# Latent attention in a fused eight-stage kernel: fp32r scores in two parts on two row groups

## The chip, the cores and the metric

The kernel runs on one core of a Trainium2 chip. The metric is the device time of one execution in microseconds. Before the change the median of 3 runs is 1394.55 us (1391.93 to 1397.11).

## What is computed

Two layers with eight stages, each adding to the residual `x` of 2048 tokens by 128. Only the first stage is changed, causal latent attention with 16 heads. Per head 8 content and 4 rotated columns make 12:

```python
c_q = x @ W_DQ
Qc = (c_q @ W_UQ).reshape(B, S, N_HEADS, D_H).transpose(0, 2, 1, 3)
Qr = rope((c_q @ W_QR).reshape(B, S, N_HEADS, D_HR).transpose(0, 2, 1, 3))
c_kv = x @ W_DKV
Kc = (c_kv @ W_UK).reshape(B, S, N_HEADS, D_H).transpose(0, 2, 1, 3)
Kr = broadcast(rope((x @ W_KR)[:, None, :, :]))
V = (c_kv @ W_UV).reshape(B, S, N_HEADS, D_H).transpose(0, 2, 1, 3)
Q = concatenate([Qc, Qr]); K = concatenate([Kc, Kr])
scores = clip(einsum('bhqd,bhkd->bhqk', Q, K), -80.0, 80.0)
weights = softmax(where(causal, scores, -inf) / sqrt(12))
attn = einsum('bhqk,bhkd->bhqd', weights, V)
x = x + attn @ W_O
```

## The kernel before, in words

Each engine has one hand-written stream; semaphores order them. Stage 0 runs in this order. SP loads `x` in four blocks of 512 tokens, then the weights (`mla_load`, L289 to L300). The layer norm (`ln_follow`, `ln_gpsimd`, `ln_tensor`, `ln_scalar`) gives `xnT`, the normalised input with features on partitions. `mla_tensor` projects it: L487 and L488 give the columns to be rotated, twice (plain and with neighbours swapped), and the query's latent; DVE multiplies by `cosT` and `sinT` (L417, L419), POOL adds (L338). L493 gives V, which ACT copies into `vpad`, 32 columns per head, which POOL has cleared (L2141).

Queries and keys (L507 to L510) then come in 16 pieces `QK` of 96 rows by 512 tokens. Each piece is split into three bf16 parts: ACT rounds (L390), DVE subtracts (L427), ACT rounds again (L381), POOL subtracts (L344). The parts go to DRAM (`mla_sync.out`, L308) and come back as `stack[g % 2]` (`back`, L322), where one head's 12 rows stand six times under each other: the six products of parts listed in `COMBOS` are thus one matmul over 72 rows, in bf16. `stack[1]` is cleared by POOL (L2151, L2152) inside the loop, after unit (0, 1, 7).

The loop goes over 160 `UNITS` (g, qb, kt): head group g of four heads, query block qb of 512, key tile kt of 128, up to the diagonal, so 4, 8, 12 and 16 units for the four qb, 40 per group. A unit has two halves h of two heads. Per half: PE multiplies (`scores`, L524) into one of three PSUM pairs; ACT takes exp into `pring`, a ring of six (L405); DVE clips (L458); on the four diagonal units of a block POOL masks (L354). Two units later PE multiplies by the values (`values`, L539, fp32, four heads side by side on column groups). A diagonal unit starts at column `first_col` (0, 128, 256, 384), so its exps are narrower. After a block's last unit DVE copies (L437), PE turns (L547), DVE normalises (L443, L446). `prepare` in POOL's stream also places work of the next stage between units: row numbers (L687 to L698), tokens (L702 to L704) and one-hot tables (L710) in group 3.

After the loop PE turns the output (L567), ACT copies it (L409), PE multiplies by W_O (L571), DVE adds to `x` and starts the next layer norm. The decay of a later stage is computed before the loop: `dla_decay_vector` (L1065) and `dla_decay_scalar` (L1050; two exps and a logarithm, which needs another ACT table). `pring`, `parts` and `cosT`/`sinT` share words; so ACT waits for all parts to have left (L396, L397) before the first exp.

## Time and profile before

| | us |
|---|---|
| median of 3 runs | 1394.55 (1391.93 to 1397.11) |
| the profiled execution | 1395.64 |
| its span | 1393.9 |
| PE busy in the span | 1253.7 (90%) |
| DVE busy | 914.6 (66%) |
| ACT busy | 729.0 (52%) |
| POOL busy | 534.5 (38%) |

The span runs from the first to the last instruction. Busy times are sums over eight stages with different limits, so a share says little of one of them; the slices, windows and timelines say more. PEld is PE's weight loading, which runs beside its matmuls. PEclk is the granted share of 2.4 GHz. In a group line the second number after the bar is the mean of one instruction; instructions of one engine overlap a little, so the distance between starts is read from timelines. On PE the end of a matmul is modelled, and the starts are what counts.

### The profile page before, as it was taken

The page shows a single profiled execution, that of the slowest core. Times are in us where ns is not written, and L with a number is a line of the kernel's source. Part 1 is how long each engine was busy: PE and PEld are TensorE (multiplying, and loading weights), DVE is VectorE, ACT ScalarE, POOL GpSimd, SP SyncE. Part 2 cuts the span into 40 slices and gives each one's busy share as a digit, 9 for nine tenths or more (in the row PEclk, how much of TensorE's full clock was granted, in tenths as well). Part 3 has the DMA queues.
Part 4 walks back from the last instruction along what each step waited for, and adds up shares of the span by engine and source line. Part 5 has one row for each costly group of instructions (what it writes and reads, how often), then busy time and mean ns, then how long its engine had stood idle before and what let it go on. Part 6 is the DMA issues. An engine that isn't in the chain of part 4 may idle for free.

```text
span 1393.9 us, 22330 instructions
## 1 busy us (share of the span) xinstructions
PE 1253.7 (90%) x8443; PEld 882.4 (63%) x8443; DVE 914.6 (66%) x2130; ACT 729.0 (52%) x1094; POOL 534.5 (38%) x532
## 2 busy tenths in 40 slices
PE   6468999999975957999999999989997899999998
PEld 3112222222264846878888888867775799987886
DVE  5247777776867785875565757577666366667665
ACT  3457898998913122743334333355555444465554
POOL 6424332227642434432233323245555000045554
PEclk9779999999977987979999999999999899999999
DMA  3745231300010003100000000121100000103200
GB/s 92 140 116 68 28 43 23 47 1 2 0 39 0 1 1 122 43 1 1 2 1 2 1 2 2 34 90 61 61 0 1 1 1 1 62 1 123 69 8 16
DMA packets 22411, 45.56 MB, mean 33 GB/s; under 512 B 4160, under 2 KB 14304, under 8 KB 21472
## 3 DMA queue, kind: packets, MB, share of 16 engines
q1 hardware_dynamic: 22304, 44.13, 12.8%
q8 instruction: 67, 1.10, 0.3%
q14 instruction: 40, 0.33, 0.1%
HBM read 38.22 MB, written 5.90 MB: 32 GB/s over the span
## 4 chain that ended last, share of the span: by engine, by line
PE 73%; DVE 13%; POOL 5%; ACT 3%; issue 3%; SPq 1%; DMA 1%; POOLq 0%; ACTq 0%; DVEq 0%
PE pair L1703 11%; PE pair L539 9%; PE pair L524 7%; PE pair L1864 6%; PE pair L1503 4%; PE pair L2070 4%; PE pair L1535 3%; PE pair L2043 3%; DVE xn L147 2%; PE pair L1577 2%; PE pair L1525 2%; PE pair L1560 2%; PE pair L1565 2%; PE pair L1541 2%; PE pair L2055 2%
## 5 line engine op out<-in xcount | busy, mean ns | idle before, releaser
L405 ACT ACTIVATE arena<-pair 128x1024 f32<-128x1024 f32 (+3 forms) x320 | 263.8, 904 | 36.9 <-PE pair L524 33.1
L458 DVE TENSOR_SCALAR arena<-arena 128x1024 f32<-128x1024 f32 (+3 forms) x320 | 209.2, 669 | 99.8 <-ACT arena L405 95.7
L1703 PE MATMUL pair<-rounded 128*128 128x512 f32 x864 | 222.5, 394 | 0.0
L1774 POOL TENSOR_TENSOR arena<-arena 128x512 f32<-128x512 f32 x128 | 165.4, 1293 | 130.0 <-ACT arena L1713 128.3
L1703 PEld LDWEIGHTS pair<-rounded 128*128 128x128 f32 x864 | 161.8, 189 | 34.3 <-ACT arena L1713 0.2
L524 PE MATMUL pair<-rounded 128*128 128x512 bf16 (+3 forms) x640 | 151.6, 356 | 31.6 <-DMA rounded<-split_parts 23.9
L1730 DVE TENSOR_TENSOR pair<-pair,arena 128x512 f32<-128x512 f32 x144 | 100.3, 697 | 95.3 <-POOL arena L1774 91.1
L539 PE MATMUL pair<-arena 128*32 128x512 f32 (+3 forms) x1280 | 153.6, 552 | 9.7 <-DVE arena L458 4.9
L524 PEld LDWEIGHTS pair<-rounded 128*128 128x128 bf16 x640 | 48.8, 99 | 172.2 <-ACT arena L405 107.1
L354 POOL TENSOR_SCALAR_AFFINE_SELECT arena<-arena 128x256 f32<-128x256 f32 x128 | 64.8, 534 | 202.3 <-DVE arena L458 202.3
L1301 POOL TENSOR_TENSOR arena<-arena 128x512 f32<-128x512 f32 x64 | 80.3, 1287 | 157.5 <-ACT rounded L1334 157.5
L1713 ACT ACTIVATE arena<-pair 128x512 f32<-128x512 f32 x144 | 86.0, 598 | 96.8 <-PE pair L1703 96.1
L1864 PE MATMUL pair<-rounded 128*128 128x512 f32 x432 | 123.7, 396 | 10.7 <-DVE rounded L1735 10.7
L1720 ACT ACTIVATE rounded<-pair 128x512 fp32r<-128x512 f32 x144 | 86.2, 599 | 43.8 <-DVE pair L1730 35.7
L1333 ACT ACTIVATE arena<-pair 128x512 f32<-128x512 f32 x64 | 39.8, 622 | 127.4 <-PE pair L1503 127.4
L1864 PEld LDWEIGHTS pair<-rounded 128*128 128x128 f32 x432 | 80.6, 189 | 32.1 <-DVE rounded L1735 15.8
L1735 DVE TENSOR_TENSOR rounded<-pair,rounded 128x512 fp32r<-128x512 f32 x144 | 97.8, 679 | 0.2
L162 POOL TENSOR_SCALAR ve<-mv 128x4 f32<-128x4 f32 x32 | 7.4, 230 | 229.8 <-DVE mv L141 229.8
L539 PEld LDWEIGHTS pair<-arena 128*32 128x32 f32 x1280 | 26.0, 109 | 69.1 <-issue 50.5
L1414 DVE TENSOR_TENSOR rounded<-pair,rounded 128x512 fp32r<-128x512 f32 x64 | 44.2, 691 | 38.5 <-ACT rounded L1334 38.5
L2070 PE MATMUL pair<-arena 128*128 128x128 f32 x512 | 67.6, 279 | 1.0 <-DVE arena L1972 1.0
L2070 PEld LDWEIGHTS pair<-arena 128*128 128x128 f32 x512 | 62.7, 191 | 3.5 <-DVE arena L1972 1.5
(329 smaller groups left out, 2254.0 us busy)
## 6 DMA issues: line engine op xcount, KB each, us to landing
arena<-combine SPq DMA_DIRECT2D x32, 512.0 KB, 5.3
rounded<-split_parts SPq DMA_DIRECT2D x48, 192.0 KB
split_parts<-arena SPq DMA_DIRECT2D x16, 288.0 KB, 5.4
arena<-in_G_w SPq DMA_DIRECT2D x3, 1152.0 KB, 10.1
x<-in_x SPq DMA_DIRECT2D x4, 256.0 KB, 3.6
arena<-in_C_wqkT SPq DMA_DIRECT2D x1, 1024.0 KB, 4.8
arena<-in_C_wnat SPq DMA_DIRECT2D x1, 1024.0 KB, 4.8
out<-x SPq DMA_DIRECT2D x4, 256.0 KB, 2.3
```

The costliest lines, as they stand in the source:

```text
L405: act.activation(pring[:, m % 6, :, c:NB], pair[m % 3][:, :, c:NB], ACT.Exp, scale=float(1.0 / np.sqrt(np.float32(DQK)))).then_inc(a_exp, 1)
L458: dve.tensor_scalar(pring[:, m % 6, :, c:NB], pring[:, m % 6, :, c:NB], 1.0 / top, top, ALU.max, ALU.min).then_inc(a_clip, 1)
L524: ins = pe.matmul(pair[m % 3][:, i, c:NB], stack[g % 2][1][:, head, P * kt:P * (kt + 1)], stack[g % 2][0][:, head, NB * qb + c:NB * (qb + 1)])
L539: ins = pe.matmul(bank[6 + j % 2][32 * head:32 * head + 32, c:NB], vpad[:, kt, 4 * g + head, :], pring[:, m % 6, head % 2, c:NB], start=(k ...
L1703: ins = pe.matmul(bank[mm % 2] if a == 0 else bank[2 + mm % 4], source[:, GI * e + P * i:GI * e + P * (i + 1)], xr[:, v, NB * b:NB * (b + ...
L1713: act.activation(g_s[:, mm % 3, :], bank[mm % 2], ACT.Silu).then_inc(g_silu, 1)
L1720: act.activation(g_hh[:, mm % 4, 0, :], bank[2 + mm % 4], ACT.Copy).then_inc(g_hi, 1)
L1730: dve.tensor_tensor(bank[2 + mm % 4], bank[2 + mm % 4], g_s[:, mm % 3, :], ALU.mult).then_inc(g_mul, 1)
L1735: dve.tensor_tensor(g_hh[:, mm % 4, 1, :], bank[2 + mm % 4], g_hh[:, mm % 4, 0, :].bitcast(F32), ALU.subtract).then_inc(g_lo, 1)
L1774: pool.tensor_tensor(g_s[:, mm % 3, :], g_s[:, mm % 3, :], weights_of(rep, b)[:, e - 1, :], ALU.mult).then_inc(g_sw, 1)
L1864: ins = pe.matmul(bank[6 + b % 2], source[:, GI * e + P * i:GI * e + P * (i + 1)], g_hh[:, mm % 4, v, :], start=(m == begins[b] and q == 0 ...
L2070: ins = pe.matmul(bank[6 + t % 2][:, 0:P], d_pT[:, i, P * q:P * (q + 1)], d_v[:, 4 * i + q, :], start=(i == 0 and q == 0), stop=(i == 3 an ...
```

## The change

**Parts and stack.** Queries and keys are split into two fp32r parts instead of three bf16 ones. One head's 12 rows stand three times under each other, at rows 0, 12 and 32 of a strip of 64 (`ROWS`, `QPART`, `KPART`), two heads in the 128 rows. `scores` issues the two heads of a half on row groups 0 and 64 (`tile_position`). Diagonal scores start at column 128 at the latest. `parts` has words of its own; `cosT` and `sinT` still share those of `pring`.

**Projections.** Their input `z` has four strips of 32 rows: query and key, rotated and latent. Query and key projections are issued side by side on two row groups (`prepare`). They enter the ring of the three PSUM pairs as items of their own (`RING`, `AHEAD`): "direct" items write the stack of group 0 in place (ACT a scaled pass, DVE the second; four query blocks, before units 0, 1, 6, 13), "rope" items the second half of the rotation (before unit 0), "compact" items make the parts of the other groups (before units 9, 11, 16, 18), which go through DRAM as before. Items of direct and compact take two slots each, the query's and the key's.

**Order.** The layer norm of stage 0 is interleaved with the projections. The clear of `vpad` is split over DVE, POOL and ACT; POOL first fills `cosT` and `sinT`, and SP waits for that before it loads their strips. POOL clears `stack[1]` before its first mask. The row numbers move from unit (0, 2, 11) to (1, 1, 7). Both parts of the decay move behind the attention loop.

The diff, cut to its core:

```diff
-COMBOS = [(0, 0), (0, 1), (1, 0), (0, 2), (2, 0), (1, 1)]
+ROWS = [0, 12, 32]
+QPART, KPART = [0, 0, 1], [0, 1, 0]
...
-        stack = [[rounded.take(4, S, dtype=BF16) for _ in range(2)] for _ in range(2)]
-        parts = arena.take(2, 3, S, dtype=BF16)
-        arena.at -= 3 * S
+        stack = [[rounded.take(2, S) for _ in range(2)] for _ in range(2)]
+        parts = rounded.take(2, 2, 2, NB)
         cosT, sinT = arena.take(S), arena.take(S)
         arena.at -= 2 * S
         pring = arena.take(6, 2, NB)
         resid_words = arena.at
-        resid = arena.take(2, NB)
-        rope1, rope2 = arena.take(2, NB), arena.take(2, NB)
-        arena.at -= 4 * NB
+        ropes = arena.take(2, NB)
...
+        AHEAD = {0: [("direct", 0)] + [("rope", b) for b in range(G)], 1: [("direct", 1)], 6: [("direct", 2)],
+                 13: [("direct", 3)], 9: [("compact", 0)], 11: [("compact", 1)], 16: [("compact", 2)], 18: [("compact", 3)]}
...
+            for j in range(4):
+                sp.dma_start(m_wab[:, j, 64:96], I["WABr"][j % 2, :, 0:32]).then_inc(a_w2, 16)
+            for j in (0, 2):
+                sp.dma_start(m_wab[:, j, 32:64], I["WABr"][0, :, 32:64]).then_inc(a_w2, 16)
+            sp.dma_start(m_w[0:32, 0:CP], I["WQc"][0:32, 0:CP]).then_inc(a_w2, 16)
+            sp.dma_start(m_w[0:32, CP:2 * CP], I["WQc"][32:64, CP:2 * CP]).then_inc(a_w2, 16)
+            sp.dma_start(m_w[32:64, :], I["WQc"][96:P, :]).then_inc(a_w2, 16)
+            sp.dma_start(m_w[64:96, :], I["WKsel"][64:96, :]).then_inc(a_w2, 16)
+            sp.dma_start(m_w[96:P, :], I["WUKc"]).then_inc(a_w2, 16)
+            sp.wait_ge(m_zeroed, 2)
+            for rows in (slice(0, 32), slice(64, 96)):
+                sp.dma_start(cosT[rows, :], I["cosT"][rows, :]).then_inc(a_w2, 16)
+                sp.dma_start(sinT[rows, :], I["sinT"][rows, :]).then_inc(a_w2, 16)
+            sp.dma_start(m_wo, I["WO"]).then_inc(a_wo2, 16)
...
+            def out(c):
+
+                _, side, b = compacts[c]
+                cols = slice(2 * NB * b, 2 * NB * (b + 1))
+                sp.wait_ge(a_clip, place[compacts[c]] + 1)
+                for a in range(2):
+                    sp.dma_start(scratch[side, a, :, :, cols].rearrange("c p n -> p c n"),
+                                 parts[0:CP, c % 2, a].bitcast(BF16)).then_inc(a_parts[c % 2], 16)
...
+            for c in range(len(compacts)):
+                out(c)
+            back(1)
             ffn_load(sp)
-            for g in range(1, 4):
-                back(g)
+            back(2)
+            back(3)
...
+            for b in range(G):
+                pool.wait_ge(a_clip, place[("rope", 0, b)] + 1)
+                rope_add(pool, 1, b)
+            pool.memset(stack[1][0].bitcast(F32), 0.0)
+            pool.memset(stack[1][1].bitcast(F32), 0.0).then_inc(a_zero, 1)
...
+            for m, (kind, n, h) in enumerate(RING):
+                if kind == "rope":
+                    continue
+                act.wait_ge(a_scores, m + 1)
+                if kind == "scores":
+                    _, qb, kt = UNITS[n]
+                    c = first_col(qb, kt)
+                    r = 2 * n + h
+                    if r >= 6:
+                        act.wait_ge(a_pv, (r - 6) // 2 + 1)
+                    elif r == 0:
+                        act.wait_ge(a_clip, place[("rope", 0, G - 1)] + 1)
+                    act.activation(pring[:, r % 6, :, c:NB], pair[m % 3][:, :, c:NB], ACT.Exp,
+                                   scale=float(1.0 / np.sqrt(np.float32(DQK)))).then_inc(a_exp, 1)
+                elif kind == "direct":
+                    act.activation(stack[0][n][:, :, NB * h:NB * (h + 1)], pair[m % 3][:, :, :], ACT.Identity,
+                                   scale=m_sel[:, 2 * n:2 * n + 1]).then_inc(a_exp, 1)
+                else:
+                    c = compacts.index((kind, n, h))
+                    if c >= 2:
+                        act.wait_ge(a_parts[c % 2], 32 * (c // 2))
+                    act.activation(parts[0:CP, c % 2, :, 0, :], pair[m % 3][0:CP, :, :], ACT.Copy).then_inc(a_exp, 1)
...
+            def rope(half, b, home):
+                cols = slice(NB * b, NB * (b + 1))
+                if 4 * half + b >= 2:
+                    dve.wait_ge(a_z, 4 * half + b - 1)
+                dve.tensor_tensor(z[:, half, cols], home[:, 0, :], cosT[:, cols], ALU.mult)
+                return dve.tensor_tensor(ropes[:, b % 2], home[:, 1, :], sinT[:, cols], ALU.mult)
...
+            for m, (kind, n, h) in enumerate(RING):
+                if kind == "rope":
+                    dve.wait_ge(a_scores, m + 1)
+                    rope(1, h, pair[m % 3]).then_inc(a_clip, 1)
+                    continue
+                dve.wait_ge(a_exp, exp_to[m])
+                if kind == "direct":
+                    to = stack[0][n][:, :, NB * h:NB * (h + 1)]
+                    dve.scalar_tensor_tensor(to, pair[m % 3][:, :, :], m_sel[:, 2 * n + 1:2 * n + 2], to.bitcast(F32),
+                                             ALU.mult, ALU.add).then_inc(a_clip, 1)
+                elif kind == "compact":
+                    c = compacts.index((kind, n, h))
+                    dve.tensor_tensor(parts[0:CP, c % 2, :, 1, :], pair[m % 3][0:CP, :, :],
+                                      parts[0:CP, c % 2, :, 0, :].bitcast(F32), ALU.subtract).then_inc(a_clip, 1)
...
+            dla_decay_vector(dve, 0)
+            dla_decay_vector(dve, 1)
...
+            ln_group_tensor(pe, 0, 0)
+            ln_group_tensor(pe, 0, 1)
+            project(0)
+            ln_group_tensor(pe, 0, 2)
+            project(1)
+            ln_group_tensor(pe, 0, 3)
+            project(2)
+            value(0)
+            value(1)
+            project(3)
+            value(2)
+            value(3)
...
+            def free(m):
+                if m < 3:
+                    pe.wait_ge(a_rope, (4, 2, 3)[m])
+                elif RING[m - 3][0] == "scores":
+                    pe.wait_ge(a_exp, exp_to[m - 3])
                 else:
-                    pe.matmul(bank[n % 4][0:CP, :], m_wkc[:, cols], xnT[:, xcol(b)], start=True, stop=False)
-                    pe.matmul(bank[n % 4][0:CP, :], m_wkr[:, cols], zq[:, NB * b:NB * (b + 1)],
-                              start=False, stop=True).then_inc(a_qk, 1)
+                    pe.wait_ge(a_clip, m - 2)
+
+            def twist(m):
+                _, _, b = RING[m]
+                free(m)
+                for a in range(2):
+                    ins = pe.matmul(pair[m % 3][:, a, :], m_wab[:, 2 + a, :], xnT[:, xcol(b)])
+                ins.then_inc(a_scores, 1)
...
+            def prepare(m):
+
+                kind, _, b = RING[m]
+                free(m)
+                free(m + 1)
+                if m == 0:
+                    pe.wait_ge(m_zeroed, 8)
+                pe.wait_ge(a_z, b + 1 if kind == "direct" else G + b + 1)
+                for a in range(2):
+                    for side in range(2):
+                        rows = slice(64 * side, 64 * side + 64)
+                        half, n = (0, P) if kind == "direct" else (a, CP)
+                        w = m_wd if kind == "direct" else m_w
+                        ins = pe.matmul(pair[(m + side) % 3][0:n, a, :], w[rows, n * a:n * (a + 1)],
+                                        z[rows, half, NB * b:NB * (b + 1)], tile_position=(64 * side, 0))
+                        if a == 1:
+                            ins.then_inc(a_scores, 1)
...
+                c = min(first_col(qb, kt), P)
+                if kt == 0 and g == 0:
+                    pe.wait_ge(a_clip, place[("direct", 1, qb)] + 1)
+                if kt == 0 and qb == 0 and g:
+                    pe.wait_ge(a_stack[g % 2], 192 * (g // 2 + g % 2))
                 for h in range(2):
-                    m = 2 * n + h
-                    if m >= 3:
-                        pe.wait_ge(a_exp, m - 2)
+                    m = place[("scores", n, h)]
+                    free(m)
                     for i in range(2):
-                        head = 2 * h + i
-                        ins = pe.matmul(pair[m % 3][:, i, c:NB], stack[g % 2][1][:, head, P * kt:P * (kt + 1)],
-                                        stack[g % 2][0][:, head, NB * qb + c:NB * (qb + 1)])
+                        rows = slice(64 * i, 64 * (i + 1))
+                        ins = pe.matmul(pair[m % 3][:, i, c:NB], stack[g % 2][1][rows, h, P * kt:P * (kt + 1)],
+                                        stack[g % 2][0][rows, h, NB * qb + c:NB * (qb + 1)], tile_position=(64 * i, 0))
...
+                for kind, b in AHEAD.get(n, []):
+                    if kind == "rope":
+                        twist(place[(kind, 0, b)])
+                    else:
+                        prepare(place[(kind, 0, b)])
...
-            pool.memset(vpad, 0.0).then_inc(a_vzero, 1)
-            pool.wait_ge(a_vzero, 1)
+            pool.memset(cosT, 1.0).then_inc(m_zeroed, 1)
+            pool.memset(sinT, 0.0).then_inc(m_zeroed, 1)
+            ln_rstd_group(pool, 0, 0)
+            ln_rstd_group(pool, 0, 1)
+            mla_select_gpsimd(pool)
+            ln_rstd_group(pool, 0, 2)
+            ln_rstd_group(pool, 0, 3)
+            mla_copies_gpsimd(pool)
+            pool.memset(vpad[:, 4:10], 0.0).then_inc(a_vzero, 1)
...
-                if (g, qb, kt) == (0, 1, 7):
-                    for part in range(4):
-                        pool.wait_ge(a_parts[part], 16 * G)
-                    pool.memset(stack[1][0].bitcast(F32), 0.0)
-                    pool.memset(stack[1][1].bitcast(F32), 0.0).then_inc(a_zero, 1)
-                if (g, qb, kt) == (0, 2, 11):
+                if (g, qb, kt) == (1, 1, 7):
...
+            act.activation(vpad[:, 10:16].rearrange("p t (a h) d -> p (t a) (h d)", a=4),
+                           ident[:, :].unsqueeze(1).broadcast_to([P, 24, P]), ACT.Copy, scale=0.0).then_inc(a_vzero, 1)
```

## Rows read from the trace of the kernel before

**Rows 1.** the page's 40 slices; tenths busy, PEclk the granted clock.

```profile
PE   6468999999975957999999999989997899999998
...
ACT  3457898998913122743334333355555444465554
...
PEclk9779999999977987979999999999999899999999
```

**Rows 2.** the chain of waits up to 31 us; columns: start us, us, what.

```profile
17.48 1.11 PE pair L191 x4
...
22.50 0.86 PE pair L488 x2
...
26.81 3.63 PE pair L493 x32
```

**Rows 3.** timeline of ACT, 53 to 81 us; in brackets the idle time before, its releaser.

```profile
53.96 1.28 ACT L1055 ACT_TABLE_LOAD   x1
...
80.71 1.28 ACT L405 ACT_TABLE_LOAD   x1 [25.26 <-DMA split_parts<-arena]
```

**Rows 4.** groups 0, 1, 3; window, us, PE, PEld, DVE, ACT, POOL (count), PEclk, DMA, GB/s.

```profile
82.00:162.50 80.50, 73.63 (x473) 19.52 (x474) 60.05 (x98) 66.04 (x80) 34.22 (x45) 0.91 0.28 40
162.50:235.00 72.50, 71.29 (x498) 19.98 (x496) 54.40 (x104) 65.92 (x80) 19.89 (x36) 1.00 0.26 34
...
307.40:385.20 77.80, 73.36 (x512) 20.30 (x509) 58.49 (x105) 65.92 (x80) 55.07 (x53) 0.98 0.01 1
```

**Rows 5.** timeline of PE, one unit at 214 us.

```profile
214.19 1.04 PE L524 MATMUL pair<-rounded 128*128 128x512 bf16 x4
...
215.15 1.07 PE L539 MATMUL pair<-arena 128*32 128x512 f32 x8
...
216.15 1.04 PE L524 MATMUL pair<-rounded 128*128 128x512 bf16 x4
```

**Rows 6.** timeline of ACT, six full exps in group 0.

```profile
90.14 5.61 ACT L405 ACTIVATE arena<-pair 128x1024 f32<-128x1024 f32 x6 [1.51 <-PE pair L524]
```

**Rows 7.** timeline of PE at 1320 us: fp32r matmuls of 512 columns.

```profile
1320.28 0.85 PE L1864 MATMUL pair<-rounded 128*128 128x512 f32 x3
```

**Rows 8.** groups by form, 720 to 800 us; busy us, mean ns of one.

```profile
L1525 PE MATMUL pair<-arena 128*128 128x128 f32 x64 | 7.8, 275 | 0.0
...
L1518 PE MATMUL pair<-arena 64*128 64x128 f32 x80 | 5.8, 285 | 0.0
```

**Rows 9.** groups by form, 200 to 300 us.

```profile
L405 ACT ACTIVATE arena<-pair 128x1024 f32<-128x1024 f32 x80 | 76.4, 1034 | 5.2 <-PE pair L524 4.3
L458 DVE TENSOR_SCALAR arena<-arena 128x1024 f32<-128x1024 f32 x80 | 56.1, 706 | 21.9 <-ACT arena L405 21.7
...
L405 ACT ACTIVATE arena<-pair 128x256 f32<-128x256 f32 x10 | 3.3, 381 | 2.4 <-PE pair L524 2.4
```

**Rows 10.** DMA issues to 130 us; size, median us to landing.

```profile
split_parts<-arena SPq DMA_DIRECT2D x16, 288.0 KB, 5.4
...
arena<-in_sinT SPq DMA_DIRECT2D x1, 768.0 KB, 9.5
```

**Rows 11.** timeline, 104 to 114 us, POOL and DVE.

```profile
104.32 3.51 POOL L2151 MEMSET rounded<- 128x4096 f32 x1
...
105.23 8.39 DVE L458 TENSOR_SCALAR arena<-arena 128x1024 f32<-128x1024 f32 x4 [1.49 <-ACT arena L405]
```

**Rows 12.** timeline of POOL, group 3.

```profile
314.18 12.52 POOL L710 TENSOR_SCALAR rounded<-arena 128x256 fp32r<-128x256 f32 x8
```

**Rows 13.** timeline, 0 to 32 us, SP's queue and DVE.

```profile
7.71 0.43 SPq L300 DMA_DIRECT2D arena<-in_sinT  x1
...
21.75 0.69 DVE L417 TENSOR_TENSOR arena<-pair,arena 96x512 f32<-96x512 f32 x1 [3.53 <-PE pair L488]
```

**Rows 14.** two windows in which PE is not fully busy; columns as in rows 4.

```profile
1040.00:1050.00 10.00, 8.62 (x39) 6.78 (x38) 8.33 (x21) 4.82 (x9) 5.97 (x6) 1.00 0.00 1
...
320.00:330.00 10.00, 7.83 (x56) 2.44 (x52) 6.45 (x16) 6.76 (x10) 9.03 (x10) 0.92 0.01 2
```

272 lines of the change are left out of this document (121 added, 151 removed).

## The prediction

> **What bounds the kernel now.** I read the page's 40 slices first, 34.8 us each [rows 1]. In slices 1 to 3 TensorE (PE) has 6, 4 and 6 tenths, and its clock is down in 2 and 3. In slices 5 to 11 PE stands at 9 and ScalarE (ACT) at 8 or 9; from slice 12 on ACT is mostly below 6. The change touches only what lies in the first 11 slices, so I look there and leave the rest, from 385 us on, as it is.
>
> Next the chain of waits up to the first exp. The layer norm of stage 0 leaves it at 18.6 us, the projections and the values' product at 30.4 [rows 2]; then comes the three-way split of queries and keys (ACT, VectorE (DVE) and GpSimd (POOL) in turns). From 55.4 on ACT is idle for 25.26 us, until the last of the parts has landed in DRAM [rows 3]. It waits for all parts before its first exp (L396, L397), because `pring`, into which exp writes, shares its words with `parts`. A table load of 1.28 us follows, so the first exp starts at 82.0.
>
> Then the steady part. The attention runs through four groups of 80 exps. Groups 1 and 2 take 72.5 and 72.4 us each, at full clock (1.00, which is 2.4 GHz) [rows 4]. In one unit of 512 queries by 128 keys, the score matmuls start at 214.19, the value matmuls at 215.15, the next scores at 216.15 [rows 5]: 0.96 us of scores and 1.00 us of values, back to back, 1.96 us per unit. ACT needs two exps per unit. Where nothing holds it back, six of them take 5.61 us, of which the last is 1.04 long, so they start (5.61 - 1.04) / 5 = 0.91 us apart [rows 6], 1.82 per unit. PE is the bound, and ACT stands only 0.14 us behind it.
>
> **What the faster scores are worth.** Scores change from bf16 (128 rows, of which 72 are used) to fp32r, two heads at a time on rows 0 to 63 and 64 to 127. In a later stage three fp32r matmuls of 512 columns take 0.85 us with the last at 0.39, so they start 0.23 us apart [rows 7]. Whether two row groups run side by side is shown by L1518: 80 instructions of 64 rows and 128 columns are busy 5.8 us, 0.073 each, while the full-row ones of L1525 need 7.8 / 64 = 0.122 each [rows 8]. So a pair costs about 0.23 us, two pairs 0.46. Today four bf16 matmuls at about 0.215 would be 0.86 and the stretch is 0.96, so about 0.10 goes to the change of tiling; I keep it: 0.56. A PE unit becomes 0.56 + 1.00 = 1.56 us, and ACT with 1.82 is the bound: 0.14 us less per full unit.
>
> The Trainium skill (TensorEngine Tiling (Array Packing), PSUM Bottleneck) says that tiling speeds up TensorE but not the emptying of PSUM, which may become the bound. The sum above says the same in this kernel's numbers: by the faster PE alone a unit would fall by 0.40 us, by the rule only to ACT's pace.
>
> At the diagonal the exps get narrow. By the forms' means, 1034 ns for 1024 elements and 381 for 256, some 0.22 us per step of 256 [rows 9], they start 0.91, 0.69, 0.48 and 0.26 apart, so four diagonal units cost ACT 2 x 2.34 = 4.7. One group is then 24 x 1.82 + 4 x 4.7 = 62.5 us of ACT, against 72.4 now. PE can't follow there: the values run two units behind, so while ACT has narrow work PE still has 1.00 us of wide values per unit. The diff also keeps narrow scores at 384 columns (`min(first_col, P)`), where they were 256 and 128 wide. Walking through a block with 0.56 and 1.00, and the ring of three score buffers, ACT idles about 1.0 us where a block changes, and 1.7 in the short block of four units. That makes 62.5 + 3 x 1.0 + 1.7 = 67.2 per group. Bounds: 64.5 (hardly any idling) and 69.5.
>
> **What moves into the loop.** Instead of the chain before the loop, the first group's stack is made on the spot ("direct", 4 times), the second half of the rotation ("rope", 4 times) stands before unit 0, and the compact parts for groups 1 to 3 ("compact", 4 times) are made between units 9 and 18. Of the direct and compact items two slots stand before the first exp, 14 after it. Each is one 1024-element pass on ACT, 0.93 by [rows 6]: 13.0 us, all on the bound, since ACT has no room left. On PE each pair of items is 8 fp32 instructions of 512 columns; two of them take 0.86 in a row [rows 2], and in row pairs the eight take some 1.7 us, which fits under ACT's 1.86. But their buffer comes free only after the DVE pass, not after ACT's: some 0.6 us for each of seven, 4.0 in all (bounds 1 and 8).
>
> Parts go out through two buffers. The third and fourth item need the DMAs of the first two landed, and there are 3.6 us of exps in between, plus a little. The nearest row has 5.4 us from issue to landing for 288 KB [rows 10], and these are four of 384 KB. I take 2 us at each of the two places, 4.0 (bounds 0 and 9). On SP, `back(1)` and the FFN's loads are queued behind these DMAs, but group 1's stack must land 30 us later, so that is hidden.
>
> **The memsets.** POOL clears `stack[1]` (L2151, L2152) in the middle of group 0 today. They take 3.51 and 3.51, and four DVE clips beside them take 8.39 [rows 11] instead of 4 x 0.71 = 2.8 [rows 9]. After the change the same two stand on POOL behind the eighth rotation add, just as the first exp ends. Queued behind them are POOL's masks of unit 0, and by the row above DVE's clips wait too; PE waits for DVE's pass of the direct item. Group 0's extra over groups 1 and 2 is 80.5 - 72.4 = 8.1 today [rows 4], made of this stall and a cold start. I take 8.5 after (bounds 5 and 12): it moves and does not go. The one-hot tables in group 3 hold the masks back as now: POOL works 12.5 us on eight of them [rows 12], and group 3 has 77.8 - 72.4 = 5.4 over the others [rows 4], some 1.8 of it the drain behind the last exp. I take 6.0.
>
> **The start.** `a_w2` now counts 15 small DMAs. Today the last of eleven weight DMAs is issued at 7.71 [rows 13], the first at 2.91, some 0.47 apart; so the fourth of the fold goes out at 4.4 and the fifteenth behind it at about 11.5. Today's last table lands 9.5 after its issue, with 1.5 MB of tables under way [rows 10]. Now 1.0 MB goes: about 16.5 (bounds 15 and 19.5). The vpad clear, on POOL today, is split over three engines, so the layer norm runs earlier, but PE stands in front of the weights' wait. From 16.5: projections and V with two turned norm groups between them, 13 us (today 18.6 to 30.4, 12 us [rows 2]); direct scores 1.7, to 31.2. Then it is DVE's turn: one ACT pass and two DVE passes (1.2 each: 0.69 for 512 columns [rows 13], of which each overlaps the next a little) to 34.8, four rotations of 1.3 to 40.0. The table load of 1.28 before the first exp goes, since the logarithm that forces it comes after the attention. First exp at 40.0 instead of 82.0: 42.0 us less.
>
> **The tail.** The decay's activations now stand on ACT between the last exp and the copy of the attention output, with their table load of 1.28 [rows 3], and wait for two DVE operations that stand behind DVE's last block; the copies and with them the output matmuls are queued behind. Together some 2.2 us (0.4 + 0.3 + 1.28 + 0.2), of which about 1.2 lie beside PE's four transposes (1.11 in [rows 2]). I add 1.0.
>
> **The sum** on the profiled execution, span 1393.9: the attention was 82.0 to 385.2, 303.2 us. It becomes 4 x 67.2 + 13.0 + 4.0 + 4.0 + 8.5 + 6.0 = 304.3. What scores give back (4 x 5.2 = 20.8) is eaten by the items and their waits. So: -42.0 + 1.1 + 1.0 = -39.9, span 1354.0. The profiled execution lasts 1.7 more than its span (1395.64), so 1355.7, and it is 1.1 over the median of the runs (1394.55). That gives 1354.6, rounded to 1355.
>
> **The rivals.** *Clock (slower).* With ACT as the bound, PE stops for some 0.25 us in each unit. If that lets its clock fall to 1.2 GHz, a unit is 2 x 1.56 = 3.1 us, 1.3 more than ACT's 1.82. The gain of 40 us is gone with 31 of the 160 units, and with half of them cold the kernel would be 64 us slower, about 1459. Against: 1040 to 1050 us has PE busy 8.62 of 10 at clock 1.00; for: 320 to 330 has 7.83 and 0.92, but there PE stood still in one piece [rows 14]. Chance 0.06. The Trainium skill (TensorE: Matmul & The Clock Gate, A second HAM failure mode: psum-queue depth-cycling) describes just this, a PE that idles shortly between groups of matmuls while it cycles through PSUM buffers and whose clock swings. By it the slower time would come out; the windows at 0.8 to 0.9 busy don't agree so far.
>
> *Row groups don't overlap (no change).* A unit's scores are 4 x 0.23 + 0.1 = 1.0, PE stays the bound at 2.0, the widened diagonal adds 2.6 per group, and the seven pairs of items take twice as long: 4 x 75 + 42 = 342 for the attention, 39 more, minus 42 at the start: about 1393. L1518 speaks against it. Chance 0.04.
>
> *Items and waits dearer (less gain).* DVE, POOL or the parts' DMAs at their upper bounds: 4 + 5 + 3.5 + 4 (start) = 16.5 more, about 1371. Chance 0.17. For it: every such wait also empties a ring of three.
>
> *Cheaper (more gain).* Group at 64.5, parts' wait zero: about 1340. Chance 0.10.
>
> **How the numbers follow.** Forecast 1355, chance 0.63, its own range 1344 to 1365. The range for 8 in 10 reaches into the dearer and the cheaper case: 1338 to 1378. About 0.5%, 7 us, is what can be told from no change. Faster takes the forecast, the cheaper and nearly all of the dearer case, 0.89; same the overlap rival, 0.05; slower the clock, 0.06.
>
> **What would show it.** First exp near 40 us, its table load gone. In groups 1 and 2: 80 exps in about 67 us, ACT nearly without idle time in the wide units, the score matmuls starting in pairs, score stretch 0.56. PEclk at 9 in these slices. In group 0 the ACT idle just after the first exps, behind POOL's memsets. A first exp after 45 would say that the start was mis-sized; groups at 72 that the row groups do not overlap; a clock below 0.9 in groups 1 and 2 that the clock rival holds.

## The result, and the profile after

The changed kernel takes 1383.56 us (median of 4 runs, 1382.89 to 1384.36), the kernel before 1395.8 beside it; the recorded ratio is 0.9932, 95% interval 0.9909 to 0.9955. The gain is 12 us by the medians and 6 to 13 us by the interval, where 40 were forecast, and 1383.56 lies above the range (1338 to 1378). The profiled run lasts 1383.9, its span is 1382.2.

The page's 40 slices of the kernel after, tenths busy (as rows 1):

```profile
PE   6688999998885857989999999989997899999998
...
ACT  3468898988722233823333333355554444465554
...
PEclk9889999999977978979999999999998899999999
```

Set against [rows 1], ACT has 8 in the fourth slice where it had 7, but it falls to 2 in slice 12, where it fell to 1 before. What was won at the start was spent in between. The windows of group 0 in four parts, then groups 1, 2 and 3 (columns as in [rows 4]):

```profile
43.00:60.80 17.80, 8.98 (x40) 3.18 (x40) 13.12 (x10) 7.42 (x11) 12.20 (x11) 0.71 0.00 1
60.80:88.50 27.70, 20.04 (x126) 6.73 (x124) 17.53 (x28) 18.97 (x23) 3.65 (x8) 0.93 0.24 69
88.50:126.30 37.80, 30.73 (x174) 9.44 (x172) 23.29 (x36) 26.32 (x31) 4.00 (x9) 0.83 0.44 125
126.30:154.90 28.60, 27.61 (x202) 8.64 (x201) 21.75 (x38) 27.06 (x33) 4.14 (x9) 1.00 0.90 135
154.90:225.80 70.90, 66.60 (x498) 21.71 (x496) 56.06 (x104) 63.90 (x81) 30.78 (x47) 1.00 0.27 35
225.80:296.60 70.80, 66.88 (x498) 21.83 (x496) 53.98 (x104) 63.91 (x81) 16.27 (x33) 1.00 0.26 34
296.60:372.80 76.20, 67.85 (x511) 21.93 (x509) 58.07 (x105) 64.02 (x80) 56.42 (x53) 0.98 0.00 1
```

Group 0 takes 111.8 us (80.5 before), groups 1 and 2 70.9 and 70.8 (72.5 before), group 3 76.2 (77.8 before), all against [rows 4]. No engine is busy for all of group 0, and PE's granted clock is 0.71 to 0.93 in its first three parts and 1.00 in the last. The attention lasts from 42.9 to 372.8; what follows takes 1009.4 us against 1008.7 before.

The start of the kernel after, in its timeline (columns: start us, us, instruction, in brackets the idle time before and what ended it). The first exp stands at 42.94, without a table load in front:

```profile
8.95 2.03 PE L192 MATMUL pair<-ident,xn 128*128 128x128 f32 x8
...
17.13 3.75 PE L546 MATMUL pair<-xnT,arena 128*128 128x512 f32 x4 [6.15 <-DMA arena<-in_sinT]
...
21.52 2.70 PE L546 MATMUL pair<-xnT,arena 128*128 128x512 f32 x4
...
24.06 0.60 PE L192 MATMUL pair<-ident,xn 128*128 128x128 f32 x4
...
24.50 1.88 PE L546 MATMUL pair<-xnT,arena 128*128 128x512 f32 x4
...
31.60 1.99 PE L599 MATMUL pair<-arena 64*128 64x512 f32 x8
...
42.94 1.94 ACT L437 ACTIVATE arena<-pair 128x1024 f32<-128x1024 f32 x2 [7.20 <-DVE arena L459]
```

Just behind it, the memsets of `stack[1]`:

```profile
43.99 8.23 DVE L513 TENSOR_SCALAR arena<-arena 128x1024 f32<-128x1024 f32 x2 [1.15 <-ACT arena L437]
...
44.12 3.52 POOL L365 MEMSET rounded<- 128x4096 f32 x1
...
47.57 3.52 POOL L366 MEMSET rounded<- 128x4096 f32 x1
...
54.21 0.81 ACT L437 ACTIVATE arena<-pair 128x768 f32<-128x768 f32 x1 [5.34 <-PE pair L616]
```

DVE's two clips take 8.23 us, as long as the memsets, and the item's DVE pass, PE's next scores and ACT's next exp wait in a row behind them. Block 0 of group 0 takes 17.7 us, that of group 1 7.1.

A full unit in group 1, and the item of unit 9 in group 0:

```profile
168.62 0.73 PE L616 MATMUL pair<-rounded 64*128 64x512 f32 x4
...
169.28 1.06 PE L631 MATMUL pair<-arena 128*32 128x512 f32 x8
...
170.28 0.30 PEld L616 LDWEIGHTS pair<-rounded 64*128 64x128 f32 x4 [0.84 <-ACT arena L437]
```

```profile
89.67 2.84 PE L599 MATMUL pair<-arena 64*128 64x512 f32 x8
...
92.55 2.12 ACT L440 ACTIVATE rounded<-pair,arena 128x1024 fp32r<-128x1024 f32 x2 [2.27 <-PE pair L599]
93.69 2.48 DVE L503 SCALAR_TENSOR_TENSOR rounded<-pair,arena,rounded 128x1024 fp32r<-128x1024 f32 x2 [2.69 <-ACT rounded L440]
...
95.03 0.80 PE L616 MATMUL pair<-rounded 64*128 64x512 f32 x2 [2.29 <-DVE rounded L503]
```

The scores take 169.28 - 168.62 = 0.66 us, the values 1.00, and ACT sets the pace of a full unit. In the item PE, ACT, DVE and PE again work one after the other, each idle for 2.3 to 2.7 us meanwhile. The granted clock is 0.50 from 88.1 to 91.3, so the 2.84 us of PE are mostly those of the lower level; the same eight matmuls take 1.99 at 31.60.

At the end of a block of group 1 PE waits for a mask, and ACT for PE:

```profile
172.97 0.19 PEld L631 LDWEIGHTS pair<-arena 128*32 128x32 f32 x8 [0.85 <-DVE arena L513]
173.00 1.06 PE L631 MATMUL pair<-arena 128*32 128x512 f32 x8 [0.56 <-POOL arena L374]
...
174.48 0.66 ACT L437 ACTIVATE arena<-pair 128x256 f32<-128x256 f32 x2 [0.96 <-PE pair L616]
```

The page's group for the value matmuls puts 10.2 of their 11.4 us of idle time on this mask:

```profile
L631 PE MATMUL pair<-arena 128*32 128x512 f32 (+3 forms) x1280 | 156.1, 561 | 11.4 <-POOL arena L374 10.2
```

### The profile page after: what moved, and what is told of

Read it like the earlier page. It is cut to its first block, busy times and chain, and to the rows that moved or that the text cites. A ratio compares the mean times of both kernels' runs of the same rounds, so it can differ in the third digit from the quotient of the medians.

```text
span 1382.2 us, 22391 instructions
## 1 busy us (share of the span) xinstructions
PE 1238.9 (90%) x8474; PEld 890.8 (64%) x8474; DVE 927.3 (67%) x2150; ACT 720.5 (52%) x1078; POOL 520.0 (38%) x532
## 4 chain that ended last, share of the span: by engine, by line
PE 68%; DVE 15%; ACT 7%; POOL 4%; issue 4%; SPq 1%; DMA 0%; POOLq 0%; ACTq 0%; DVEq 0%
PE pair L1800 11%; PE pair L631 6%; PE pair L1961 6%; ACT arena L437 5%; PE pair L1600 4%; PE pair L2167 4%; PE pair L616 4%; PE pair L1632 3%; PE pair L2140 3%; DVE arena L513 2%; PE pair L1674 2%; PE pair L1622 2%; PE pair L1657 2%; PE pair L1662 2%; PE pair L1638 2%
## 5 line engine op out<-in xcount | busy, mean ns | idle before, releaser
L437 ACT ACTIVATE arena<-pair 128x1024 f32<-128x1024 f32 (+3 forms) x320 | 258.1, 956 | 50.0 <-PE pair L616 42.7
L513 DVE TENSOR_SCALAR arena<-arena 128x1024 f32<-128x1024 f32 (+3 forms) x320 | 209.9, 678 | 70.1 <-ACT arena L437 67.9
L631 PE MATMUL pair<-arena 128*32 128x512 f32 (+3 forms) x1280 | 156.1, 561 | 11.4 <-POOL arena L374 10.2
L616 PE MATMUL pair<-rounded 64*128 64x512 f32 (+1 forms) x640 | 133.2, 473 | 26.8 <-DVE rounded L503 12.3
L616 PEld LDWEIGHTS pair<-rounded 64*128 64x128 f32 x640 | 56.3, 190 | 154.1 <-ACT arena L437 108.3
L1961 PE MATMUL pair<-rounded 128*128 128x512 f32 x432 | 123.5, 395 | 10.7 <-DVE rounded L1832 10.7
L1961 PEld LDWEIGHTS pair<-rounded 128*128 128x128 f32 x432 | 80.5, 189 | 32.0 <-DVE rounded L1832 15.8
L2167 PE MATMUL pair<-arena 128*128 128x128 f32 x512 | 67.6, 279 | 1.0 <-DVE arena L2069 1.0
## 6 DMA issues: line engine op xcount, KB each, us to landing
arena<-in_G_w SPq DMA_DIRECT2D x3, 1152.0 KB, 10.2
```

The lines of the kernel that those rows point to most:

```text
L437: act.activation(pring[:, r % 6, :, c:NB], pair[m % 3][:, :, c:NB], ACT.Exp, scale=float(1.0 / np.sqrt(np.float32(DQK)))).then_inc(a_exp, 1)
L513: dve.tensor_scalar(pring[:, r, :, c:NB], pring[:, r, :, c:NB], 1.0 / top, top, ALU.max, ALU.min).then_inc(a_clip, 1)
L616: ins = pe.matmul(pair[m % 3][:, i, c:NB], stack[g % 2][1][rows, h, P * kt:P * (kt + 1)], stack[g % 2][0][rows, h, NB * qb + c:NB * (qb + ...
L631: ins = pe.matmul(bank[6 + j % 2][32 * head:32 * head + 32, c:NB], vpad[:, kt, 4 * g + head, :], pring[:, r % 6, head % 2, c:NB], start=(k ...
L1961: ins = pe.matmul(bank[6 + b % 2], source[:, GI * e + P * i:GI * e + P * (i + 1)], g_hh[:, mm % 4, v, :], start=(m == begins[b] and q == 0 ...
L2167: ins = pe.matmul(bank[6 + t % 2][:, 0:P], d_pT[:, i, P * q:P * (q + 1)], d_v[:, 4 * i + q, :], start=(i == 0 and q == 0), stop=(i == 3 an ...
```

## The experiments

Times are medians in us; "group n" is the time between the first exps of group n and of the next one in the profiled run, group 3 to the end of the attention. The changed kernel stands at 1383.6 with groups 111.8, 70.9, 70.8 and 76.2. Diffs are against the changed kernel unless another is named.

**1. No masks.** This kernel leaves out the causal masks (POOL's affine selects).

```diff
-                        pool.affine_select(out=pring[:, r, :, c:c + P], in_=pring[:, r, :, c:c + P],
...
-                if masked[n]:
-                    pe.wait_ge(a_mask, masks_to[n])
```

> The changed kernel without the causal masks (POOL's affine selects in the attention loop are left out, and PE does not wait for them; POOL still waits where it waited). Theory: at the end of each block PE stands in front of the values of the first diagonal unit, whose mask is not there yet, and the next scores are queued behind it, so ACT idles. Then the third diagonal unit falls from 2.1 to about 1.5 us between exps, groups 1 and 2 from 70.9 to about 67.5, and the 3.6 us stall behind the one-hot tables in group 3 goes too: about 1365 against the changed kernel's 1383.6. Rival, PE's own work at the diagonal (scores kept 384 columns wide, values of full width beside narrow exps) sets the pace: groups stay above 70, about 1380.

Measured 1372.75, ratio 0.9837 (0.9812 to 0.9861). Groups 109.5, 68.4, 68.4, 70.7. Its windows of groups 1 and 3:

```profile
152.27:220.67 68.40, 66.59 (x498) 21.70 (x496) 54.22 (x104) 63.94 (x80) 14.20 (x14) 1.00 0.29 37
289.10:359.80 70.70, 66.80 (x516) 21.91 (x512) 57.33 (x105) 64.45 (x80) 39.66 (x20) 1.00 0.00 1
```

ACT's busy time is what it was (63.94 against 63.90), the group is 2.5 us shorter. So the mask costs 2.5 us per group, and in group 3 another 3.0. The starts of the exps say where: the third diagonal unit of each block falls by 0.6 (from 2.11 to 1.49 in the second block of group 1), the others hardly move. The theory was nearer than the rival, but 7.7 us too hopeful: 1.2 us per group over my 67.2 aren't the mask's. Nearly all of them lie in the three longer blocks: there the last three diagonal units still take 1.38, 1.49 and 1.39, together 1.4 over the 2.86 of ACT's own pace, where I had put 1.0.

**2. Values between the halves of the scores.**

```diff
-                scores(n)
-                if n >= 2:
-                    values(n - 2)
+                scores(n, 0)
+                if n >= 3:
+                    values(n - 3)
...
+                scores(n, 1)
```

> The changed kernel with one reordering on PE: the values of a unit are issued between the two score halves of the unit three later, so the first half of the next scores no longer stands behind values that wait for a mask. Theory of the mask wait: the first exps of the narrow units no longer wait, some 1 us per block, groups 1 and 2 at about 68, total about 1371. Rival, PE's own work at the diagonal: the order changes nothing, groups at 70 to 71, total 1380 to 1384. If the extra changes of tiling between halves cost PE 0.1 us each, wide units rise above 1.82 and the time is about 1390.

Measured 1388.29, ratio 0.9949 (0.9932 to 0.9965); missed. The third diagonal unit falls from about 2.1 to 1.54 us, but the second rises from 1.38 to 1.78 and the unit with the turn from 1.85 to 2.25: groups 1 and 2 stay at 70.7. Group 0 grows by 7 us, with a granted clock of 0.84 over it (0.88 in the changed kernel); why wasn't tried. This order moves the wait and doesn't remove it.

**3. Items of one slot.** Half `a` of both sides goes through one score buffer, the other half directly behind.

```diff
-                free(m)
-                free(m + 1)
+                free(m)
...
-                        prepare(place[(kind, 0, b)])
+                        prepare(place[(kind, 0, b)])
+                        prepare(place[(kind, 1, b)])
```

> The changed kernel with direct and compact items cut the other way: an item holds one half of both query and key in one PSUM pair, so it needs one slot of the ring instead of two; same arithmetic, same places in the loop. Theory: a pair of items costs 5 us because it takes two of three slots, so PE (2.0), ACT (1.0) and DVE (1.2) run one after another; with one slot each, PE works on an item while ACT still has exps: 3 us per pair, group 0 some 12 us shorter, total about 1371. Rival, the items' own work on ACT and DVE or the parts' DMAs set the price: group 0 within 3 us of 111.8, total 1381 to 1386.

Measured 1386.56, ratio 0.9942 (0.992 to 0.9964); missed, group 0 is 4 us longer. The timeline of ACT shows what took the place, a wait that the changed kernel doesn't have:

```profile
114.96 1.93 ACT L449 ACTIVATE rounded<-pair 96x1024 fp32r<-96x1024 f32 x2 [5.05 <-DMA split_parts<-rounded]
```

Two items now follow each other, and the next pair finds its part buffers not yet sent (10.8 us in two places). Where no other item is near, a unit with a pair of one-slot items takes 4.1 us instead of 5.1, and not 3 as the theory had it.

**4. The clear on ACT, before the loop.**

```diff
-            pool.memset(stack[1][0].bitcast(F32), 0.0)
-            pool.memset(stack[1][1].bitcast(F32), 0.0).then_inc(a_zero, 1)
...
+                if b == 1:
+                    for side in range(2):
+                        ins = act.activation(stack[1][side].rearrange("p h (t n) -> p (h t) n", n=P),
+                                             ident[:, :].unsqueeze(1).broadcast_to([P, 32, P]), ACT.Copy, scale=0.0)
+                    ins.then_inc(a_zero, 1)
```

> The changed kernel with the clear of stack 1 moved from POOL, where it stands behind the rotation, to ACT between the second and third norm group, where ACT idles for 10 us. Theory: POOL's two memsets of 3.5 us hold DVE's clips back (8.23 us for two), and through the ring PE and ACT; without them the first block takes about 9 us instead of 17.7, total about 1375, with no cold clock at 50 to 60 us. Rival, the first block is slow because direct items and ring fill it: first block within 2 us of 17.7, total 1382 to 1385.

Measured 1379.04, ratio 0.9884 (0.986 to 0.9908). Block 0 falls from 17.7 to 11.8 us; its clips now take 0.74 and 0.86:

```profile
43.76 0.74 DVE L516 TENSOR_SCALAR arena<-arena 128x1024 f32<-128x1024 f32 x1 [1.15 <-ACT arena L440]
...
44.68 0.86 DVE L516 TENSOR_SCALAR arena<-arena 128x1024 f32<-128x1024 f32 x1 [0.17 <-ACT arena L440]
```

So the memsets alone cost 6.0 us, 4.5 of which reach the end. The result lies between the two expectations (block 0 at 9 us, or within 2 of 17.7): 4.7 us are left over a plain block, most of them in the unit with the item (5.12 us for 1.82).

**5. One-slot items in every second unit, 1 to 27.**

```diff
+                 1: [("direct", 0, 1)], 3: [("direct", 1, 1)], 5: [("direct", 0, 2)], 7: [("direct", 1, 2)],
+                 9: [("direct", 0, 3)], 11: [("direct", 1, 3)]}
+        AHEAD.update({13 + 2 * i: [("compact", i % 2, i // 2)] for i in range(8)})
```

> The changed kernel with the one-slot items of the third experiment, but never two in a row: at least one unit of scores stands between two items (every second unit from 1 to 27), and the parts leave per half, so that a buffer is used again only four units later. Two items side by side cost some 5 us although ACT works only 2 us on them. If they cost it because an item behind an item empties the ring (and in the third experiment because the parts' DMAs were waited for, 8.7 us in two units), each costs about 1.2 here and group 0 falls from 111.8 to about 97, total about 1368. If the sums of PE, ACT and DVE in a unit with an item (2.7, 2.8 and 2.5 us), which wait for each other in series, or the cold clock set the price, group 0 stays above 106, total above 1378.

Measured 1386.77, ratio 0.9933 (0.9911 to 0.9955); missed. A unit with an item takes 3.19 us and the next 1.95, together 1.52 over two plain ones (3.62), so next to a full unit an item costs little more than the 1.2 that I expected. But the last unit of group 0 takes 13.4 us. I didn't see this wait before experiment 7.

**6. Diagonal key tiles in turn with full ones, groups 0 to 2.**

```diff
+            turns = [(kt, 4 * qb + kt) for kt in range(4)]
+            return [kt for both in turns for kt in both] + list(range(4, 4 * qb))
```

> The changed kernel with another order of key tiles in groups 0 to 2: from the second query block on, the four diagonal tiles alternate with the first four full ones, and the other full tiles come last (the row numbers and tokens of the next stage move to the end of the diagonal tiles of the last block of groups 1 and 2). Theory: the diagonal costs because four narrow units stand together, so ACT runs dry while PE works on wide values and waits for masks; spread out, PE has as much as ACT in every two units. Groups 1 and 2 fall from 70.9 to about 66, total about 1371. Rival, the time is lost at the block's end whatever the order (the turn, the copy by DVE): groups stay at 70, total 1381 or more.

Measured 1377.29, ratio 0.9867 (0.9847 to 0.9886). Group 1 of this kernel, with all its masks, in one window:

```profile
151.30:219.80 68.50, 66.53 (x500) 21.48 (x496) 53.87 (x105) 64.28 (x82) 26.07 (x43) 1.00 0.31 43
```

68.5 is what the kernel without masks has, but it comes about in another way. Block 0 keeps its order and takes 7.3 us, where it takes 6.5 without masks; the second block takes 13.1, where it takes 13.4 without masks and 14.0 in the changed kernel. So in the longer blocks the order hides the wait for the mask (PE waits 0.5 us for POOL in the whole group, 2.2 before the edit) and gives back some of the narrow units' own time besides. The time lies between the two expectations: groups 0, 1 and 2 fell by 3.4, 2.4 and 2.3 us, and group 3 keeps its order and its 76.5.

**7. Experiments 4, 5 and 6 together.**

> The clear of stack 1 on ACT (fourth experiment), the spaced one-slot items (fifth) and the spread diagonal (sixth) together. If the three losses are separate, the gains add: 5 + 15 + 12 us, total about 1352. If the items' price is set by the sums of the engines, or one loss hides behind another, 1360 to 1370.

Measured 1376.0, ratio 0.986 (0.984 to 0.988), 24 us above the theory. Timeline of SyncE's queue, which holds the FFN's loads behind the stack's, and of PE:

```profile
129.76 7.81 SPq L779 DMA_DIRECT2D arena<-in_F_bx  x1
...
148.79 1.22 PE L625 MATMUL pair<-rounded 64*128 64x512 f32 x4 [12.14 <-DMA rounded<-split_parts]
```

The items end at unit 27 instead of 18, and group 1's stack, which can leave DRAM only when all parts are in it, isn't there at unit 40. Without that wait group 0 is 96.4 us.

**8. Narrow scores at 256 columns.**

```diff
-                c = min(first_col(qb, kt), P)
+                c = min(first_col(qb, kt), 256)
```

> The changed kernel with diagonal scores at 256 columns where it writes 384 (start column at most 256 instead of 128). If the widened scores hold the diagonal up, the third and fourth diagonal unit fall by 0.1 us each, groups 1 and 2 from 70.9 to about 70.2, total about 1381. If the mask wait hides them, no change: 1383 to 1384. If fp32r is slower per column at 256 columns, the units grow.

Measured 1382.43, ratio 0.9905 (0.9883 to 0.9927): 1.1 us, between the first expectation (1381) and the second (1383 to 1384). Group 1 falls by 0.45 us, 0.05 for each third and fourth diagonal unit. Group 2 rises to 71.9, since its first block takes 1.4 us more at a granted clock of 0.57 (226 to 230 us), and group 3's first block does the same. So the 1.1 us can't be read as the price of the columns; 17 gives another one.

**9. As 7, and the FFN's loads behind the stack's.**

```diff
             back(1)
+            sp.wait_ge(a_stack[1], 12 * 16)
             ffn_load(sp)
```

> The combined kernel before it, with one line more: SyncE waits until group 1's stack has landed before it issues the FFN's loads. In the trace of the combined kernel PE stood still for 13.05 us at the first unit of group 1, behind those stack loads, whose landing shared the DMA engines with 2 MB of FFN loads, and the next block was 1.2 us longer. Theory (that wait is a shortage of DMA at that place, nothing else): 1376.0 - 12 - 1.2 = about 1363 us, group 0 at 96 us. Rival (the stack's own twelve transfers are slow by themselves, or the FFN's late loads hold POOL's masks in group 1): over 1371.

Measured 1377.41, ratio 0.9874 (0.9855 to 0.9892). The rival holds, in its first form. Timeline of SyncE's queue and of PE:

```profile
123.88 4.81 SPq L351 DMA_DIRECT2D rounded<-split_parts  x12
...
150.80 1.22 PE L626 MATMUL pair<-rounded 64*128 64x512 f32 x4 [11.41 <-DMA rounded<-split_parts]
```

Nothing else is under way, and the twelve transfers of 192 KB still need 25 us from the first packet (124.8) to the last (150.0). In the DMA row of the stretch from 124 to 147 us they move 97 GB/s, though 272 of the 398 packets have 8 KB or more:

```profile
DMA packets 398, 2.24 MB, mean 97 GB/s; under 512 B 126, under 2 KB 126, under 8 KB 126
```

The changed kernel needs them too, but its parts are out nine units earlier.

**10 to 12.** The clear and the spread with the items of the change; the spaced items with only the gate of 9; two-slot items in every fourth unit (2, 6, ... 26) with clear, spread and gate.

> The changed kernel with two edits, each run before alone: the clear of the second stack on ACT before the loop (1379.0 alone), and diagonal key tiles taken in turn with full ones in groups 0 to 2 (1377.3 alone). The items stay as in the change, two slots each. Theory (the two stalls have nothing to do with each other): 1383.6 - 4.5 - 6.3 = about 1373 us. Rival (what one gives is eaten by the items' stall or the clock in group 0): 1376 or more.

> One-slot items in every second unit as before, but the FFN's loads wait until group 1's stack has landed; nothing else of the changed kernel is touched. The run without that wait took 1386.8 us, of which 12 stood at the first unit of group 1. Theory (spacing the items was right, and its gain was hidden by that new wait): about 1374.5 us, that is 9 less than the changed kernel. Rival (items cost the same wherever they stand): 1381 or more.

> Clear on ACT and diagonal taken in turn, with the items in their two-slot form but one in every fourth unit (2, 6, 10, 14, 18, 22, 26), FFN's loads behind group 1's stack. Theory 1 (an item is dear because it takes two of the three score buffers until DVE has passed both): each of the seven still costs about 4 us over a plain unit, against 3.0 for two one-slot items: about 7 us over the one-slot kernel, 1370. Theory 2 (an item is dear mostly because close items let PE's clock fall): spaced, the clock stays up and the time is that of the one-slot kernel, 1363 to 1365.

Measured 1374.31 (0.9843, 0.9819 to 0.9868), 1385.57 (0.9929, 0.9908 to 0.9949) and 1379.12 (0.9894, 0.9868 to 0.992). The first is as expected: stalls in different places add up. The other two carry the wait for the stack, 10.5 and 10.1 us, so their times say nothing on the theories, but group 0 without the wait does. In 11 it is 102.4, 9.4 less than in the changed kernel, as its theory had it. Over a group of 68.5 the seven items cost 103.7 - 68.5 = 35 us as the change places them (10), 112.2 - 10.1 - 68.5 = 34 spaced (12), 109.3 - 11.4 - 68.5 = 29 spaced with one slot (9). Theory 1 asked for 7 us between 12 and 9, theory 2 for none: it is 4. At a granted clock of 1.00 (92.3 to 97.1) an item of two slots in 12 still has ACT and DVE wait for each other:

```profile
94.29 1.93 ACT L456 ACTIVATE rounded<-pair 96x1024 fp32r<-96x1024 f32 x2 [1.57 <-PE pair L609]
95.34 2.35 DVE L517 TENSOR_TENSOR rounded<-pair,rounded 96x1024 fp32r<-96x1024 f32 x2 [2.17 <-ACT rounded L456]
```

The profiled run of 10 is the fastest of its four, 4.5 us under their median.

**13. As 9, the stack in two halves of the columns.**

```diff
+            for c in range(4):
+                out(c)
+            back_half(0)
+            for c in range(4, 8):
+                out(c)
+            back_half(1)
```

> The spaced one-slot kernel with the clear on ACT and the diagonal in turn (1377.4), where group 1's stack is now loaded in two halves of the columns: keys and queries 0 to 1023 as soon as the parts of the first two blocks are out, the rest behind the parts of the last two, with the wait for it only before block 2 of group 1. In the trace of the kernel without this the twelve transfers of 192 KB went at 106 GB/s, 22 us, of which PE waited 11.4. Theory (PE's wait there is for the length of these transfers and for nothing else): 1377.4 - 11.4 - 1.2 = about 1365 us, group 0 at 98 us. Rival (smaller transfers are slower still, or the wait goes to block 2 of group 1): over 1372.

Measured 1372.61, ratio 0.9839 (0.9814 to 0.9864). Group 1 starts without a wait and takes 68.4, but group 0 is 106.2, not 98: the wait went into units 24 and 26 of group 0, which take 9.6 and 4.7 us where others with an item take 3.2. The time is the rival's, the place isn't.

**14 and 15. The one-hot tables cut 4, 8, 4 + 4**, on 13 and on 10.

```diff
+            for t in range((0, 4, 12)[part], (4, 12, T)[part]):
+                pool.tensor_scalar(f_gtr[:, t, :], f_row[:, 0:M], f_scol[:, t:t + 1], None, ALU.is_equal)
```

> The same with POOL's one-hot tables cut otherwise in group 3: 4, 8 and 4 + 4 tables behind blocks 0, 1 and 2 where there were 8, 8 and 4. In the changed kernel eight of them take 12.84 us on POOL, in front of the next masks, and PE waits 2.83 us for a mask there. Theory (these 2.8 us are all of it, since four tables fit beside the four wide units of block 1): 2.5 us less than with the old cut, about 1362. Rival (POOL's longer last part delays the end of the attention): the same as without or more.

> The items as in the change (two slots, units 1, 6, 9, 11, 13, 16, 18), the clear on ACT, the diagonal in turn (together 1374.3), and the one-hot tables cut 4, 8 and 4 + 4. Theory: 2.5 us less, about 1371.8; against the one-slot kernel with its stack in halves it stands 7 to 9 us higher, the price of the two-slot form (33.6 - 29.4 = 4.2 us in group 0 by the traces) and of items close together (1.6) with what is left of it unexplained. Rival (the one-slot form gains nothing once its wait is gone): both within 3 us of each other.

Measured 1368.43 (0.9805, 0.9781 to 0.983) and 1368.56 (0.9816, 0.979 to 0.9843). Group 3 is 73.3 in both, 75.0 in 10 and 77.2 in 13, so the tables' cut gives 1.7 and 3.9 us (2.5 expected). Kernel 14 stays above its 1362 because it keeps 13's wait. Between the two kernels no difference is measured, which is what the rival of 15 said and not the 7 to 9 us of its theory. In the changed kernel the wait for the mask behind the eight tables reads

```profile
317.03 1.93 PE L631 MATMUL pair<-arena 128*32 128x512 f32 x8 [2.83 <-POOL arena L374]
```

and it is gone in both. The one-slot form shows no gain yet, because of the wait in unit 24. Timeline of kernel 14, ACT and SyncE's queue:

```profile
100.66 4.81 SPq L348 DMA_DIRECT2D rounded<-split_parts  x12
105.51 20.15 SPq L334 DMA_DIRECT2D split_parts<-rounded  x8
...
115.15 1.02 ACT L476 ACTIVATE rounded<-pair 96x1024 fp32r<-96x1024 f32 x1 [6.08 <-DMA split_parts<-rounded]
```

The fifth part is issued behind the stack's twelve transfers, and the seventh item can't overwrite its buffer.

**16 and 17. As 14, the half of the stack behind the sixth part; and 256 columns at the diagonal on top.**

```diff
-            for c in range(4):
+            for c in range(6):
                 out(c)
             back_half(0)
```

> The spaced one-slot kernel with the stack in halves and the one-hot tables recut (1368.4), with one line moved: SyncE issues the first half of group 1's stack behind the sixth of the eight part transfers, not behind the fourth. In the trace of the kernel without this, unit 24 takes 8.94 us and unit 26 5.17 where items elsewhere make a unit 3.19: the fifth part's transfer is queued behind the twelve of the stack, and the seventh item can't overwrite its buffer. Theory (the two long units are that queue and nothing else): 1368.4 - 5.75 - 1.98 = about 1361 us, group 0 at 96.5 us, with no wait at the first unit of group 1. Rival (the wait only moves on to group 1, since the half then leaves some 7 us later): over 1366.

> The same, and the last diagonal's scores cover 256 columns instead of 384. Alone this edit gave 1.1 us. Theory: since ACT waits for values, not for scores there, and TensorE has idle time left, within 1.5 us of the kernel beside it. Rival (with the stalls gone the scores' columns count in full, 16 units by 4 x 0.05): 3 us less.

Measured 1361.61 (0.9756, 0.9732 to 0.978) and 1358.55 (0.9748, 0.972 to 0.9775). Group 0 is 96.4 us and the groups behind 68.5, 68.5 and 73.3. This is 22 us faster than the changed kernel, and 1361 and 96.5 were expected. The profiled run is the fastest of its four, 4 us under their median, and 1.9 us of its span are an earlier first exp (41.0) that no edit was made for. The two spans differ by 0.3 us (1355.7 and 1356.0) and the medians by 3.1 with ranges that overlap, so the extra edit of 17 isn't told apart by the whole time. By its groups it is: 67.6, 67.9 and 72.9 for 68.5, 68.5 and 73.3, 0.4 to 0.8 us each, since the two narrowest units take 1.04 and 0.83 where they took 1.16 and 0.95, with group 0 a little longer (97.4). An item of kernel 16 in the timeline:

```profile
97.66 1.10 PE L628 MATMUL pair<-arena 64*96 64x512 f32 x4
...
98.81 1.02 ACT L476 ACTIVATE rounded<-pair 96x1024 fp32r<-96x1024 f32 x1 [0.33 <-PE pair L628]
...
99.86 1.22 DVE L538 TENSOR_TENSOR rounded<-pair,rounded 96x1024 fp32r<-96x1024 f32 x1 [0.66 <-ACT rounded L476]
...
101.13 0.30 PEld L646 LDWEIGHTS pair<-rounded 64*128 64x128 f32 x4 [1.82 <-DVE rounded L538]
```

Still one engine behind the other, but with one buffer taken the others go on: ACT idles 0.33 before its pass, not 1.57 (12, at the same clock). Two of its windows in group 0 stand at full clock:

```profile
76.10:107.00 30.90, 23.65 (x174) 7.93 (x172) 22.18 (x36) 26.13 (x31) 4.17 (x9) 1.00 0.44 128
107.00:137.40 30.40, 28.76 (x210) 9.00 (x212) 23.27 (x40) 28.90 (x34) 3.97 (x8) 1.00 0.75 156
```

## Why the prediction was wrong, point by point

The forecast span was 1354.0, the measured one 1382.2. The 28.2 us are +2.9 at the start, +14.9 in the groups' base (3.7 in each of the four), +11.4 in group 0's extra, -0.7 in group 3's and -0.3 in the tail.

*The start: 42.9 for 40.0.* The weights' wait ends at 17.1 (16.5 forecast), right. The 13 us for projections and V became 14.5. Up to 23.2 us matmuls of 512 columns start 0.85 us apart, from there 0.43, so PE loses 3.0 us between 17.13 and 23.2. The kernel before has the same slow stretch, and it ends at 21.1:

```profile
18.39 1.91 PE L487 MATMUL pair<-xnT,arena 128*128 128x512 f32 x2
...
23.19 1.04 PE L487 MATMUL pair<-xnT,arena 128*128 128x512 f32 x2
```

The 12 us that I took from [rows 2] held 1.3 us of it. PE stood still for 6.15 us before the weights came, but that this made the stretch longer isn't shown: with the same pause it ends at 20.4 in kernel 16. The rest is half a us here and there.

*The row groups: right.* The scores take 0.66 (0.56 forecast), the two matmuls of a pair start within 7 ns of each other, and in full units ACT is the bound at 1.81. The overlap rival is out.

*The groups: 70.9 for 67.2, the dearest step.* What failed is the walk through a block "with 0.56 and 1.00, and the ring of three score buffers". It had PE and ACT in it, and not the chain that hangs on every diagonal unit: exp, DVE's clip (0.7), POOL's select (0.4 to 0.6), then values. Before the change PE was behind anyway and this chain lay beside its work: in group 1 PE waited 0.6 us for POOL in all, after it 2.2. With ACT as the bound it is the next to be late. Experiment 1 prices it at 2.5 us per group. Experiment 6 takes 2.4 back by order alone, most of it this wait. The other 1.2 is my 1.0 per longer block, which is 1.4: the last three diagonal units run behind ACT's pace even without masks (1). The 384-column scores have a share in it, 0.45 us in group 1 of 8 and 0.8 and 0.7 in groups 1 and 2 of 17; the rest wasn't tried.

*The items: the place right, the path of an item too short.* 13.0 + 4.0 + 4.0 = 21 us for seven two-slot items, 3.0 each; measured 35, 5.0 each (10), if all that group 0 takes over group 1 is put down to them. The term for the parts' DMA was too large, for it is zero in the changed kernel. "Under ACT's 1.86" was wrong: PE's pass isn't beside ACT's work, because an item holds two of three buffers until DVE is through, so PE's 2.0 us (2.8 at the lower clock; 1.7 forecast), ACT's 2.1 and DVE's 2.5 stand one behind the other, apart from what one free buffer covers. With one slot per item and room between, the same work costs 96.4 - 68.5 = 28 us for fourteen (16). That is 7 less. Together with the clear, the order at the diagonal and the tables' cut it brings the whole time to 1361.6. Even so one item costs 1.5 us where two units are full (5), and 2.0 over all fourteen.

*The clock rival* came true in part. In group 0 of the changed kernel the granted clock is 0.83 in 88.5 to 126.3, behind the items' gaps, and at the lower level (1.2 GHz) the values take 1.93 us instead of 1.06. In groups 1 and 2, where PE stops for a quarter of a us in every unit, it is 1.00. The Trainium skill (TensorE: Matmul & The Clock Gate, A second HAM failure mode: psum-queue depth-cycling) lets short stops between groups of matmuls lower the clock; these two groups don't agree. Group 0 isn't a case of it, for its clock falls behind stops of over 2 us. One place of another run may be: in 8, where only the diagonal's scores are narrower, the clock falls at 226 us behind narrow units in which PE is busy 3.0 of 4.0 us. Of the price of items the clock seems the smaller part. Spacing them, at clocks of 0.93 to 1.00, gave 1.6 us (12 against 10), which is no more than group 0 differs between runs with the same items (111.8, 109.5 in 1, 109.7 in 8); one slot gave another 4 to 6.

*The memset: 6.0 for 8.5*, in its bounds (5 to 12). The Trainium skill (SBUF — State Buffer, SBUF: two separate sides) says that a DVE operation in one of its two-port modes and a GpSimd one lock a shared pair of ports for a whole instruction, and that the other blocks fully. The trace agrees in the blocking: one clip of 1024 elements stands for 7.64 us beside two memsets of 3.52, and 0.74 without them. By the page the one that starts first has the ports; here the clip's record starts 0.13 us ahead of the first memset's, and the clip still waits for both.

*Group 3: 5.3 for 6.0, tail 0.7 for 1.0.* Right. The tables in front of a mask are 1.7 to 3.9 of group 3's (14, 15).

*The rivals.* "Items and waits dearer" at 1371 had the right names and too little in it; its price contained no term for the groups, and its 4 for the start is 3 by the bound of 19.5. With the group's own upper bound, 69.5, all upper bounds together give 1379, and the groups came out above even that, at 70.9. The range left out that one wrong walk-through is repeated in four groups. The forecast of a gain was right in its sign because the 39 us at the start came as they should; it owes nothing to the account of the loop, which lost 27 us where 1 was forecast.

## What to carry to other kernels

When a change takes the bound from one engine to another, walk the new block with every chain that feeds the slower loop, the ones through a third and fourth engine too; what lay hidden beside the old bound has no cover any more, and it counts once per round. Extra work that goes through a ring of buffers costs its whole chain, not its longest pass, as soon as it holds more buffers than the ring can spare: give it one buffer at a time, with rounds between. And moving work later in a loop moves its transfers towards their deadline: before doing so, look how long the transfers behind it take (25 us here) and what else is queued in front.

## What the runs showed of the hardware

PE starts at half speed, and the profile's clock doesn't show it there. In this window of the kernel after (columns as in [rows 4]) four matmuls take 3.75 us, twice what they take at 24.5:

```profile
17.00:20.90 3.90, 3.77 (x6) 1.63 (x7) 0.00 (x0) 0.00 (x0) 3.68 (x5) 1.00 0.00 0
```

The trace's record of the granted clock begins only at 23.17 us, with the full level (2.4 GHz), and the windows and slices read 1.00 where there is no record. The matmuls' starts show the lower level (1.2 GHz) up to that moment: 0.85 us apart for 512 columns, then 0.43; and the transposes, 0.22 apart at 8.95 and 0.11 at 24.06, show that PE was slow ahead of its 6.15 us of idle time too. In the kernel before the record begins at 21.14, and the matmuls change their pace there. Over all the kernels here it begins between 20.4 and 23.3 us, and the first exp mostly moves with it, from 41.0 (16) to 43.1 (15); so up to 2 us at the start come and go without an edit for it. What the start costs is read from the instructions' own times.

Twelve loads of 192 KB from DRAM, alone in the queue and mostly in packets of 8 KB or more, move 97 GB/s in all and need 25 us, while in the same kernel two stores of 384 KB move all their packets in 3.2 us (120.3 to 123.5). Why the loads are so slow wasn't tried.
